# Three orders of work in the first attention: the experts' rows, one masked tile, and the rounded copies on ScalarE

## The diff under test

The statistics, the norm, the transposes and the copies of the experts' rows move from steps 38, 40, 41, 42 to steps 51, 52, 53, 54. At step 40 VectorE masks the scores ahead of the rotation. And on ScalarE the norm of the heads for rounds 1 to 3 of groups 4 to 7 comes after the step's rounded copies; round 0 stays ahead of them.

```diff
-    X2_STATS, X2_NORMED, X2_TURNED, X2_COPIED = 38, 40, 41, 42
+    X2_STATS, X2_NORMED, X2_TURNED, X2_COPIED = 51, 52, 53, 54
+    MASK_ALSO = 40
     MASK_FIRST, NO_PRODUCTS = (1, 6), TILES * (NGR - 1) - 6
...
     def mask_first(s):
 
-        return s % TILES in MASK_FIRST or s >= NO_PRODUCTS
+        return s % TILES in MASK_FIRST or s >= NO_PRODUCTS or s == MASK_ALSO
...
                 for i, r in at(NORM, s):
-                    if i >= HKV:
+                    if i >= HKV and r == 0:
                         normalise(i, r)
                 if 0 <= s - LAG < S_:
                     high(s - LAG)
+                for i, r in at(NORM, s):
+                    if i >= HKV and r > 0:
+                        normalise(i, r)
                 if 0 <= s < S_:
                     power(s)
```

## What the kernel has to compute

```python
xn = _layernorm(x)
# attention "a": heads normalised, then rotated
q = _layernorm(q, qn_g, qn_b); k = _layernorm(k, kn_g, kn_b)
q = q * cos + _rotate_half(q) * sin
k = k * cos + _rotate_half(k) * sin
scores = einsum('bhqd,bhkd->bhqk', q, k) / sqrt(128)      # 16 heads, 4 key heads
weights = softmax(where(causal, -inf, scores))
s = einsum('bhqk,bhkd->bhqd', weights, v) @ w_o
# attention "b": the same without the heads' norm, on rmsnorm(xn)
x2 = o @ wo + residual
# the rows that the eight experts read
h = rmsnorm(x2, ff_ln_w)
logits = h @ gate_w
for e in range(8):
    ye = silu(h @ w1[e]) * (h @ w3[e]) @ w2[e]
```

## The kernel as it stood

| what | value |
|---|---|
| time, median of three runs (lowest to highest) | 556.15 us (555.34 to 556.34) |
| time of the profiled execution | 556.35 us |
| its span on the slowest core, core 3 (all cores) | 554.5 us (550.4 to 554.5) |
| TensorE busy over the span | 504.2 us, 91% |
| VectorE / ScalarE / GpSimd busy | 398.4 / 333.2 / 259.1 us |
| mean granted TensorE clock on core 3 | 0.977 of full |
| TensorE busy in 240 to 250 / 250 to 260 / 260 to 270 us | 9.27 / 6.70 / 10.00 of 10 us |
| granted clock in the same three stretches | 1.00 / 0.85 / 0.97 |

### Its profile

The page is one execution under the profiler, slowest core; times in us unless marked ns, Lnnn a source line. Parts: engine busy times, 40 slices in busy tenths (PEclk is TensorE's granted clock), DMA queues, the critical chain, the costliest instruction groups (busy, mean ns, idle before and its releaser), DMA issues. The chain is left out here.

```text
span 554.5 us, 10444 instructions; the slowest of 8 cores (550.4 to 554.5 us)
## 1 busy us (share of the span) xinstructions
PE 504.2 (91%) x3492; PEld 446.7 (81%) x3492; DVE 398.4 (72%) x1008; ACT 333.2 (60%) x810; POOL 259.1 (47%) x279
## 2 busy tenths in 40 slices
PE   2888989999999799997989999999999997799995
PEld 1766879889888688886878888999999996476774
DVE  4886688576886686986787454988999895476452
ACT  2575776574885685885775445657676662044453
POOL 1237393052384564654543001867666772224451
PEclk9998999999999999998999999988999999799999
DMA  5660100300302403000002310999778730000000
GB/s 160 168 193 31 39 1 2 96 1 1 95 2 54 157 1 89 9 1 0 2 1 83 107 39 19 311 322 261 239 245 241 237 103 1 1 0 2 1 1 17
DMA packets 24600, 46.24 MB, mean 83 GB/s; under 512 B 3666, under 2 KB 17388, under 8 KB 24548
## 3 DMA queue, kind: packets, MB, share of 16 engines
q1 hardware_dynamic: 24548, 45.58, 27.8%
HBM read 45.35 MB, written 0.22 MB: 82 GB/s over the span
## 5 line engine op out<-in xcount | busy, mean ns | idle before, releaser
L2045 POOL TENSOR_TENSOR e_gl<-e_gf,e_gh 128x212 fp32r<-128x212 f32 x56 | 47.2, 845 | 77.7 <-ACT e_gh L1918 77.3
L814 ACT ACTIVATE l_pr<-l_pr,l_nm 120x964 f32<-120x964 f32 (+4 forms) x56 | 56.0, 1000 | 26.5 <-DVE l_nm L988 26.4
L988 DVE CUSTOM_DVE_ANT_0 l_pr<-g_banks,g_mask 120x964 f32<-120x964 f32 (+3 forms) x48 | 55.2, 1151 | 16.3 <-PE g_banks L67 15.9
L65 PE MATMUL l_psO<-l_pth,l_vh 128*128 128x240 f32 (+1 forms) x192 | 57.0, 297 | 0.5 <-DVE l_ptl L994 0.5
L67 PE MATMUL g_banks<-e_xth,e_ulo 128*128 128x212 f32 x200 | 56.3, 281 | 0.0
L66 PE MATMUL g_banks<-e_xtl,e_uhi 128*128 128x212 f32 x200 | 56.2, 281 | 0.0
L65 PE MATMUL g_banks<-e_xth,e_uhi 128*128 128x212 f32 x200 | 56.0, 280 | 0.0
L822 ACT ACTIVATE l_pth<-l_psP 128x480 fp32r<-128x480 f32 (+2 forms) x78 | 39.2, 539 | 25.1 <-PE l_psP L635 25.0
L66 PE MATMUL l_psO<-l_ptl,l_vh 128*128 128x240 f32 (+1 forms) x192 | 53.3, 278 | 0.0
L67 PE MATMUL l_psO<-l_pth,l_vl 128*128 128x240 f32 (+1 forms) x192 | 53.2, 277 | 0.0
L65 PE MATMUL g_banks<-l_kh,l_qh 128*120 128x512 f32 (+4 forms) x104 | 42.9, 413 | 11.3 <-DVE l_nm L988 11.1
(11 more groups left out here) (304 smaller groups left out, 1621.3 us busy)
## 6 DMA issues: line engine op xcount, KB each, us to landing
g_w_raw<-in_w_experts SPq DMA_DIRECT2D x28, 768.0 KB, 6.6
c_w_raw<-in_w_experts SPq DMA_DIRECT2D x8, 384.0 KB, 8.8
c_raw<-in_w_qkv_c SPq DMA_DIRECT2D x8, 328.0 KB, 6.5
l_wraw<-in_w_qkv_b SPq DMA_DIRECT2D x4, 512.0 KB, 4.1
l_woraw<-in_w_o_b SPq DMA_DIRECT2D x4, 512.0 KB, 5.2
l_wraw<-in_w_qkv_a SPq DMA_DIRECT2D x4, 512.0 KB, 6.6
l_woraw<-in_w_o_a SPq DMA_DIRECT2D x4, 512.0 KB, 5.5
c_lr<-in_lora SPq DMA_DIRECT2D x12, 112.0 KB, 6.2
```

What stands on the lines that cost most here:

```text
L65: pe.matmul(out, wh, xh, start=start, stop=False)
L814: act.activation(x, x, ACT.Exp, scale=-1.0, bias=nm[0:r, c:c + 1], accum_out=rs[0:r, s:s + 1]).then_inc(probs, 1)
L988: dve.tensor_tensor_reduce(out=pr[0:r, s % NPR, 0:n], in0=psS[0:r, 0:n], in1=m, scale=-1.0, scalar=BIG, op0=ALU.add, op1=ALU.min, accum_ou ...
L2045: pool.tensor_tensor(gl[:, n % G4, :], gf[:, n % G4, :], gh[:, n % G4, :].bitcast(F32), ALU.subtract).then_inc(g_lo, 1)
```

## Expected

TensorE was taken to bound the first attention; 2.2 (mask) + 1.1 (GpSimd) + 1.5 (clock) = 4.8 us, less 0.4 for small waits, leaves 4.4 us and 551.8 us, range 549.8 to 554.2 us.

## Timing with the edit

Faster: a run takes 1.7% less time than it did.

The changed kernel took 546.14 and 547.06 us, against 555.34 to 556.34 before, at a ratio of 0.9832 (95% interval 0.9802 to 0.9862): 9.3 us faster, where 4.4 were forecast. The microseconds won are worked out from the ratio, so they differ a little from what the two medians beside it give.

A forecast was written before the change was run, and what follows sets the result against it.

The forecast's parts named there:

- the hole: Steps 40 and 41 of the first attention: TensorE's two waits and the lower clock after them would go, 4.8 us.
- 1.09 us for GpSimd's sum: Steps 40 and 41: TensorE's wait for GpSimd's rotated heads should go, 1.09 us, as GpSimd's inputs start earlier.
- 2.21 us for the mask: Step 40: TensorE's wait for the mask behind VectorE's rotation would go with masking first, 2.21 us.
- about 1.5 us at the lower clock behind: After the waits: the clock should stay up, saving an estimated 1.0 us over six score matmuls and 0.5 over the values.
- 0.4 for the end: Steps 52 to 54: small waits would cost 0.4 us, taken off the 4.8 us gain.
- The copies ahead of the norm: ScalarE: 1.01 us of copies put first let remainders and next statistics, which GpSimd's queue waits for, start earlier.
- a risk: Groups 4 to 6: norm pushed back 1.01 us could delay rotation and mask nine times, 9.1 us, giving 560.5; thought unlikely.
- the rival: Tested in the experiments: gain beyond the hole's 4.8 us comes from a higher clock in the experts' stage; no chance given.

## Review

### Why the prediction was right about the hole and wrong about the norm

**The main cause.** 4.1 of the 8.6 us won inside the first attention come from the norm's place on ScalarE: with the norm put back and the rest of the change in, the starts of VectorE's masks, one in each step, show 4.5 us won and the kernel took 551.44 us beside 555.0; the whole change shows 8.6 us by the masks, and took 546.29 beside 553.64 (on another chip) and, when first timed, 9.3 us less than before. The other 4.5 us are the hole at steps 40 and 41.

**The hole: right in its waits and its clock.** The prediction had TensorE waiting 1.09 us for GpSimd's sum and 2.21 us for the mask, and about 1.5 us at the lower clock behind, 4.8 us together, less 0.4 for the end: 4.4. With the mask and the experts' rows moved and the norm as before, the masks show 4.6 us there, a further 0.35 at steps 43 to 45, and 0.40 paid back behind: 4.5. Each single part showed its own share: with the mask alone the 2.21 us went and 1.11 stayed; with the experts' rows alone the 1.09 went and 2.21 stayed. The clock's part shows where the clock fell on some cores and not on others: with the norm's place alone, the time from the mask of step 41 to that of step 42 was 4.3 us on core 3, which kept its clock, and 5.9 in the kernel before, which is 1.6 us against the 1.5 estimated. It differs by core: the cores that lost the clock in that kernel took 5.8 to 7.2 us. Two smaller terms were not in the sum and offset each other in part: a new wait of 0.6 us for the remainders of step 41 (0.4 in the whole change), and 0.3 us of transposes of the experts' rows that left step 41. With them 1.1 + 2.2 + 1.6 - 0.6 + 0.3 gives the 4.6 us. The 0.4 us taken off for small waits at steps 52 to 54 came out as 0.40, but by luck: TensorE does not wait there, it makes these same transposes before the scores of step 54. The copies ahead of the norm were counted in as one reason for GpSimd's earlier start; put in alone, the norm's place cut that wait to 0.18 us.

**The norm outside the hole: the step that failed.** The prediction weighed the norm's later place as a risk, at nine steps (it moves at twelve, three for each of groups 4 to 7), counted it as a help to GpSimd's sum at the hole, and gave it no gain anywhere else. The gain was in a row that it had not looked for: at step 23 VectorE waits 1.09 us for the rounded copies, which stand on ScalarE behind a norm that itself idles 0.83 us for its input. Behind VectorE's wait come the statistics, the rotation and the mask of step 24, for which TensorE waits 0.73 us. The copies first, this mask starts 1.18 us earlier, and so do those of steps 31 and 38, where the same order of tiles returns; some 0.2 us is given back behind each of the first two, and step 45 has 0.65 us more. The risk did not come: with the norm's place alone changed, no step lost more than 0.2 us in the median of the cores, and the rotation of a round comes a step after its norm, as forecast. Moving the norm of round 1 alone, with the rest of the change in, gave 8.3 of the 8.6 us and the same time, 545.88 us against 546.29, so it is this round that counts.

**The parts overlap.** Alone they win 6.1, 2.9 and 2.5 us by the masks, 11.4 together, but the whole wins 8.6: the norm and the experts' rows both cut the same wait for GpSimd, and the same fall of the clock goes to more than one of them. The mask alone kept the clock at its upper level on all eight cores, the norm's place alone on four, the experts' rows alone on four others. So a part's worth depends on what else is in: the norm's place 6.1 us alone and 4.1 with the others.

**What the clock adds behind the attention** was the rival, and part of it stays open. In the profile of before, the granted clock of all eight cores fell to 0.86 to 0.90 from 350 to 390 us, in the experts' stage; in all three profiles of the changed kernel (two of the whole change, one with only round 1's norm moved) it stayed at 1.00 there. From the mask of step 55 to the end of the span the median core took 231.4 us before and 227.3 to 227.8 in those three, which is why its span fell by 13 us between the first two profiles. The kernels with a part of the change took 231.4 (mask), 231.2 (experts' rows), 230.5 (both) and 228.9 us (norm's place). Against the change as the cause stand the repeated times: there the median core fell by 8.4 us and the slowest by 7.3, no more than the 8.6 inside the attention. There is no trace of the kernel before from that chip, so it is not shown what its clock did there, nor that the higher clock belongs to the change. The 8.6 us lie within the interval of the 9.3 first measured (7.7 to 11.0 us).

The page "Trainium Architecture — The Big Picture" of the Trainium skill, section "Inside one NeuronCore", says that every engine has an instruction stream of its own and that the engines meet through semaphores alone. The traces agree: the copies of step 23 waited for nothing but their place behind the norm, and moved up by their place alone.

### What to carry to other kernels

When an engine's queue holds one operation that waits for its input and one whose input is there, look at who waits for the second, even if the engine itself is only 60% busy: here copies of 0.9 us, put into the idle time in front of a waiting norm, gave 4 us in the end, and the norm itself started no later at the step shown. A reorder that is a risk at some steps can be a gain at others; read all the steps in which it acts, not only the hole that it seems made for. And where a pattern repeats (here every seven steps), one short wait counts once for each repeat.

### What the runs showed of the hardware

The same wait of TensorE, 2.21 us for a mask, was followed by the lower clock on some cores and not on others. With the norm's place alone moved (a wait of 0.18 us ahead of it), the clock stayed at 1.00 of 2.4 GHz from mask 39 to 43 on four cores and fell to 0.86 to 0.92 in the mean on the other four. With the experts' rows alone moved (no wait ahead of it) it was again four and four, other cores, with 0.92 to 0.93 where it fell. With both waits there, 1.09 and 2.21 us, it fell on all eight, to 0.86 to 0.93. With the 1.1 us alone, and 0.6 behind, it fell on none. So the length of the wait alone does not tell, and a single profiled core does not either. Where the clock fell, the time from the mask of step 41 to that of step 42 was 1.4 to 2.9 us longer than on the cores of the same kernel that kept it.

Score matmuls at the lower clock started 0.43 us apart, with a duration of 0.63, and 0.23 us apart at the upper, with 0.40. The page "TensorE: Matmul & The Clock Gate" of the Trainium skill, section "Part 1: The HAM clock gate", has two levels, 1.2 and 2.4 GHz, and ties them to how busy the engine has been; the distances of 0.43 and 0.23 us agree with the two levels.

Away from the stretch from step 28 to 29, the time from mask to mask in the two profiles of the whole change agreed within 0.03 us on each core, while in one run the arrival of one weight block moved the cores by up to 4 us against each other. In six of the eight profiles the slowest core was the one with the longest time in that stretch.
